# TensorE's program of a four-layer convolution kernel: a loop over images, or every image written out

**Profiler page.** One profiled execution on the slowest core, in us unless ns is written; L12 is line 12 of the kernel. 1 busy time (PEld: TensorE's weight loads), 2 busy tenths in 40 slices (PEclk: granted clock), 3 DMA queues, 4 the chain that ended last, 5 costly groups with the idle time before them and its releaser, 6 DMA issues.

```text
span 3254.1 us, 124192 instructions
## 1 busy us (share of the span) xinstructions
PE 2823.7 (87%) x51470; PEld 1249.6 (38%) x51470; DVE 1487.4 (46%) x2696; ACT 1161.9 (36%) x1147; POOL 683.9 (21%) x2122
## 2 busy tenths in 40 slices
PE   1999869998699986999869998799987999879997
PEld 0354423343235542334324553233532335324443
DVE  5544345544455444554344544454534545345441
ACT  0432334423334333333333333333333333433334
POOL 2221212212122121221212222122121221212211
PEclk9999889999899998999889998899998999989999
DMA  7767488764877658777587675876758767687645
GB/s 262 211 189 194 150 322 208 194 189 164 314 193 206 201 181 300 186 191 211 191 285 184 184 227 196 276 184 180 222 226 261 185 177 207 265 247 185 168 125 209
DMA packets 115312, 687.57 MB, mean 211 GB/s; under 512 B 30976, under 2 KB 31616, under 8 KB 34048
## 3 DMA queue, kind: packets, MB, share of 16 engines
q0 software_dynamic: 56320, 339.54, 34.8%
q1 hardware_dynamic: 58368, 339.40, 34.0%
HBM read 136.95 MB, written 134.49 MB: 83 GB/s over the span
## 4 chain that ended last, share of the span: by engine, by line
PE 82%; DMA 7%; issue 6%; DVE 3%; ACT 1%; POOL 1%; DVEq 0%; SPq 0%; another core or an unknown queue 0%; ACTq 0%; POOLq 0%
PE psum L879 69%; PE psum L908 11%; DMA out<-image 5%; DMA image<-x 2%; ACT image L543 1%; DVE stats L652 1%; ACT image L519 1%; PE psum L925 0%; POOL root L372 0%; PE psum L1007 0%; PE psum L982 0%; DMA image<-image 0%; DVE square_w L746 0%; POOL image L448 0%; DVE agg L682 0%
## 5 line engine op out<-in xcount | busy, mean ns | idle before, releaser
L879 PE MATMUL psum<-image,square_w 64*32 64x512 f32 x40960 | 2270.3, 601 | 95.9 <-issue 55.8
L879 PEld LDWEIGHTS psum<-image,square_w 64*32 64x32 f32 x40960 | 1019.7, 108 | 1305.5 <-issue 1255.5
L527 ACT ACTIVATE image<-psum,square_offset 128x1024 f32<-128x1024 f32 x720 | 803.8, 1116 | 1513.1 <-PE psum L879 1328.0
L639 DVE BATCH_NORM_STATS2 stats<-image 128x6 f32<-128x512 f32 x720 | 499.4, 694 | 1073.6 <-ACT image L527 1067.4
L908 PE MATMUL psum<-image,diagonal_w 64*32 64x512 f32 x8192 | 502.2, 633 | 103.7 <-issue 75.0
L411 POOL DMA_DIRECT2D image<-image x360 | 177.7, 494 | 1590.9 <-PE psum L879 858.9
L640 DVE BATCH_NORM_STATS2 stats<-image 128x6 f32<-128x512 f32 x720 | 487.0, 676 | 0.0
L622 DVE BATCH_NORM_STATS2 raw_stats<-image 128x6 f32<-128x512 f32 x512 | 315.4, 680 | 340.0 <-DMA image<-x 326.4
L543 ACT ACTIVATE image<-psum,offset 128x1024 f32<-128x1024 f32 x232 | 251.3, 1113 | 372.0 <-DMA out<-image 154.6
L908 PEld LDWEIGHTS psum<-image,diagonal_w 64*32 64x32 f32 x8192 | 171.6, 111 | 406.6 <-issue 406.0
L413 POOL DMA_DIRECT2D image<-image x360 | 176.4, 490 | 20.4 <-issue 18.2
(11 more groups left out here) (88 smaller groups left out, 576.1 us busy)
## 6 DMA issues: line engine op xcount, KB each, us to landing
image<-image SPq DMA_DIRECT2D x752, 259.0 KB, 5.2
image<-image POOLq DMA_DIRECT2D x744, 259.0 KB, 5.2
image<-x POOLq DMA_DIRECT2D x128, 1036.0 KB, 11.0
out<-image SPq DMA_DIRECT2D x128, 1024.0 KB, 12.2
image<-image SPq DMA_DIRECT2D x16, 194.2 KB, 5.4
image<-image POOLq DMA_DIRECT2D x16, 194.2 KB, 4.2
image<-image POOLq DMA_DIRECT2D x32, 64.8 KB, 4.6
image<-image SPq DMA_DIRECT2D x16, 64.8 KB, 6.3
```

The source lines that it names most:

```text
L527: nc.scalar.activation(image[:, u, 2 * m:2 * m + 2, at:at + W], psum[:, n % 4, :, :], ACT.Identity, bias=square_offset[:, :], scale=1.0).t ...
L639: nc.vector.bn_stats(stats[:, u, 2 * m, :], image[:, u, 2 * m, at:at + W])
L879: last = nc.tensor.matmul(psum[Q * cg:Q * cg + Q, n % 4, h, :], *p[t], start=(t == 0), stop=(t == taps(layer) - 1), tile_position=(SIDE * ...
```

**Starting point.**

| what | value |
|---|---|
| measured, median of three | 3256.6 us |
| profiled execution, its time and its span | 3256.17 us, 3254.1 us |
| TensorE matmul busy | 2823.7 us, 87% of the span |
| VectorE, ScalarE, GpSimd busy | 46%, 36%, 21% |
| mean granted TensorE clock | 0.943 |
| chain that ended last | PE 82%, DMA 7%, issue 6%, DVE 3% |
| instruction DMA queues q8 and q14 | 7.05 MB and 1.59 MB |
| TensorE at the second image: flat matmuls, then big matmuls | 468.57 us for 0.50 us, then from 474.90 us |
| its first semaphore instruction of that image (L1040) | at 474.2 us |
| first 64 big matmuls of that image | 6.45 us |
| granted clock in 469 to 475, 475 to 485, 480 to 500 us | 0.50, 0.72, 0.99 |
| DMA share in 418 to 444 us (stores of image 0, loads of image 1) | 1.01 |
| shifted rows of unit 3 issued for the second image | from 483.77 us |
| steady square halves: one ScalarE eviction begins every | 2.58 us |
| an ALU instruction and a semaphore instruction of TensorE's queue | 32 ns, 51 ns |

**Computes.**

```python
# x: (8, 16, 512, 512) float32
def _gn(v, G=8, eps=1e-5):
    B_, C_, H_, W_ = v.shape
    g = v.reshape(B_, G, C_ // G, H_, W_)
    m = jnp.mean(g, axis=(2, 3, 4), keepdims=True)
    s = jnp.var(g, axis=(2, 3, 4), keepdims=True)
    return ((g - m) / jnp.sqrt(s + eps)).reshape(v.shape)
...
def _L0_conv_ref(x, w_experts, bias, fc_w, fc_b):
    pooled = x.mean(axis=(2, 3))
    routing = jax.nn.softmax(pooled @ fc_w.T + fc_b, axis=1)
    kernels = jnp.einsum('bn,noihw->boihw', routing, w_experts)
    xp = jnp.pad(x, ((0, 0), (0, 0), (1, 1), (1, 1)), mode='reflect')
...
def _L3_conv_ref(x, filter_w):
    k = filter_w.shape[-1]
    kernel = filter_w[..., :, None] * jnp.eye(k, dtype=filter_w.dtype)
...
x = x + _L0_conv_ref(_gn(x), L0_conv_w_experts, L0_conv_bias, L0_conv_fc_w, L0_conv_fc_b)
x = x + _L1_conv_ref(_gn(x), L1_conv_weight)
x = x + _L2_conv_ref(_gn(x), L2_conv_weight)
x = x + _L3_conv_ref(_gn(x), L3_conv_filter_w)
```

**Modification.** TensorE's `Fori` over the images becomes a Python loop, so that its program holds eight copies of the body, one behind the other. With `img` known at build time each wait is on a constant; the register that held the level and the wait on `filled` that stood between are gone. The programs of the other engines keep their loops. Matmuls, their order, the semaphores and their levels are the same.

```diff
--- before
+++ after
@@ square_half @@
 
                 n = 2 * u + m
                 if n >= 4:
-                    level = pe.to_reg(evict_level(img, layer, n - 4))
-                    pe.wait_ge(filled, 1)
-                    pe.wait_ge(evicted, level)
+                    pe.wait_ge(evicted, evict_level(img, layer, n - 4))
                 if m == 0:
-                    level = pe.to_reg(padded_level(img, layer, u + 1))
-                    pe.wait_ge(filled, 1)
-                    pe.wait_ge(padded[layer], level)
-                    level = pe.to_reg(square_level(img, layer, u))
-                    pe.wait_ge(filled, 1)
-                    pe.wait_ge(lower_in[ring_of(u)], level)
-                    level = pe.to_reg(square_level(img, layer, u))
-                    pe.wait_ge(filled, 1)
-                    pe.wait_ge(upper_in[ring_of(u)], level)
+                    pe.wait_ge(padded[layer], padded_level(img, layer, u + 1))
+                    pe.wait_ge(lower_in[ring_of(u)], square_level(img, layer, u))
+                    pe.wait_ge(upper_in[ring_of(u)], square_level(img, layer, u))
                     if u == UNITS - 1:
-                        level = pe.to_reg(capture_level(img, layer, 0))
-                        pe.wait_ge(filled, 1)
-                        pe.wait_ge(capture_lower, level)
-                        level = pe.to_reg(capture_level(img, layer, 1))
-                        pe.wait_ge(filled, 1)
-                        pe.wait_ge(capture_upper, level)
+                        pe.wait_ge(capture_lower, capture_level(img, layer, 0))
+                        pe.wait_ge(capture_upper, capture_level(img, layer, 1))
                 streams = []
                 for j in range(2):
                     for s in range(2):
@@ edge_columns @@
 
             def edge_columns(img):
 
-                level = pe.to_reg(img + 1)
-                pe.wait_ge(filled, 1)
-                pe.wait_ge(offset_done, level)
-                level = pe.to_reg(img * UNITS + UNITS)
-                pe.wait_ge(filled, 1)
-                pe.wait_ge(padded[LAST], level)
+                pe.wait_ge(offset_done, img + 1)
+                pe.wait_ge(padded[LAST], img * UNITS + UNITS)
                 inner = {(0, 0): (0, 15), (0, 1): (1, 14), (1, 0): (0, 15), (1, 1): (0, 14)}
                 single = {(0, 0): 15, (0, 1): 15, (1, 0): 15, (1, 1): 14}
                 for i, (m, b) in enumerate(inner):
...
@@ diagonal_half @@
                 u = ORDER[turn]
                 crosses = (u, m) in ((0, 0), (UNITS - 1, 1))
                 if n >= TURNS:
-                    level = pe.to_reg(out_level(img, n - TURNS))
-                    pe.wait_ge(filled, 1)
-                    pe.wait_ge(out_done, level)
-                level = pe.to_reg(img * UNITS + min(n + 2 if n < 2 else 3 + turn - m, UNITS))
-                pe.wait_ge(filled, 1)
-                pe.wait_ge(padded[LAST], level)
+                    pe.wait_ge(out_done, out_level(img, n - TURNS))
+                pe.wait_ge(padded[LAST], img * UNITS + min(n + 2 if n < 2 else 3 + turn - m, UNITS))
                 last = diagonal_matmuls(n, 0)
                 if crosses:
                     last.then_inc(sides_done, 1)
-                    level = pe.to_reg(img * 3 + 1 + m)
-                    pe.wait_ge(filled, 1)
-                    pe.wait_ge(sides_done, level)
+                    pe.wait_ge(sides_done, img * 3 + 1 + m)
                 last = diagonal_matmuls(n, 1)
                 last.then_inc(conv_done, 1)
...
@@ the program @@
             routing_logits(0)
             pe.wait_ge(weights_done, 1)
             flat_square(0)
-            with pe.Fori(0, N_IMG) as img:
-                level = pe.to_reg(out_level(img, -1))
-                pe.wait_ge(filled, 1)
-                pe.wait_ge(out_done, level)
+            for img in range(N_IMG):
+                pe.wait_ge(out_done, out_level(img, -1))
                 for layer in range(LAST):
                     if layer > 0:
-                        level = pe.to_reg(evict_level(img, layer - 1, HALVES - 1))
-                        pe.wait_ge(filled, 1)
-                        pe.wait_ge(evicted, level)
+                        pe.wait_ge(evicted, evict_level(img, layer - 1, HALVES - 1))
                         moments(img, layer)
-                        level = pe.to_reg(layer_level(img, layer))
-                        pe.wait_ge(filled, 1)
-                        pe.wait_ge(weights_done, level)
+                        pe.wait_ge(weights_done, layer_level(img, layer))
                     for u in range(UNITS):
                         if u == 1:
-                            level = pe.to_reg(square_layers(img, layer))
-                            pe.wait_ge(filled, 1)
-                            pe.wait_ge(square_offset_done, level)
+                            pe.wait_ge(square_offset_done, square_layers(img, layer))
                         square_half(img, layer, u, 0)
                         if layer > 0 and u == 0:
                             flat_square(layer)
                         square_half(img, layer, u, 1)
-                level = pe.to_reg(evict_level(img, LAST - 1, HALVES - 1))
-                pe.wait_ge(filled, 1)
-                pe.wait_ge(evicted, level)
+                pe.wait_ge(evicted, evict_level(img, LAST - 1, HALVES - 1))
                 moments(img, LAST)
-                level = pe.to_reg(layer_level(img, LAST))
-                pe.wait_ge(filled, 1)
-                pe.wait_ge(weights_done, level)
+                pe.wait_ge(weights_done, layer_level(img, LAST))
                 for n in range(HALVES):
                     diagonal_half(img, n)
                     if n == 0:
...
                 raw_group_mean(img + 1)
                 variance(img + 1)
                 routing_logits(img + 1)
-                level = pe.to_reg(layer_level(img + 1, 0))
-                pe.wait_ge(filled, 1)
-                pe.wait_ge(weights_done, level)
+                pe.wait_ge(weights_done, layer_level(img + 1, 0))
                 flat_square(0)
```

More of the change, by code:

```diff
@@ L946, in edge_columns @@
                 last.then_inc(sides_done, 1)
-                level = pe.to_reg(img * 3 + 3)
-                pe.wait_ge(filled, 1)
-                pe.wait_ge(sides_done, level)
+                pe.wait_ge(sides_done, img * 3 + 3)
                 for m, u in ((0, 0), (1, UNITS - 1)):
@@ L998, in moments @@
             def moments(img, layer):
-                level = pe.to_reg(square_layers(img, layer - 1))
-                pe.wait_ge(filled, 1)
-                pe.wait_ge(early_done, level)
+                pe.wait_ge(early_done, square_layers(img, layer - 1))
                 nc.tensor.matmul(moments_ps, group_avg[:, WHOLE, :], early_agg[:, :], start=True, stop=False, skip_group_check=True)
-                level = pe.to_reg(layer_level(img, layer))
-                pe.wait_ge(filled, 1)
-                pe.wait_ge(agg_done, level)
+                pe.wait_ge(agg_done, layer_level(img, layer))
                 nc.tensor.matmul(moments_ps, group_avg[:, LAST_PART, :], agg[:, :], start=False, stop=True, skip_group_check=True).then_inc(mean_done, 1)
             def raw_group_mean(c):
-                level = pe.to_reg(layer_level(c, 0))
-                pe.wait_ge(filled, 1)
-                pe.wait_ge(agg_done, level)
+                pe.wait_ge(agg_done, layer_level(c, 0))
                 nc.tensor.matmul(raw_mean_ps, group_avg[:, WHOLE, :], agg[:, 0:1], start=True, stop=True).then_inc(mean_done, 1)
             def variance(c):
-                level = pe.to_reg(c + 1)
-                pe.wait_ge(filled, 1)
-                pe.wait_ge(var_p_done, level)
+                pe.wait_ge(var_p_done, c + 1)
                 nc.tensor.matmul(var_ps, group_avg[:, WHOLE, :], var_p[:, :], start=True, stop=True).then_inc(var_done, 1)
             def routing_logits(c):
-                level = pe.to_reg(c + 1)
-                pe.wait_ge(filled, 1)
-                pe.wait_ge(zed_done, level)
+                pe.wait_ge(zed_done, c + 1)
                 nc.tensor.matmul(logit_ps, ones[:, :], zed[:, :], start=True, stop=True).then_inc(logit_done, 1)
```

**Predicted.** TensorE, busy for 87% of the span, was taken to bound the kernel where the change acts. The sum was 3256.6 - 43 = 3213.6, given as 3214 us, as a little may be lost to late helpers; range 3202 to 3228.

**Outcome.** Faster: a run takes 2.4% less time than it did.

The changed kernel takes 3177.4 us (median of six runs, 3173.6 to 3185.6) against 3259.9 us: a ratio of 0.9755, 95% interval 0.9741 to 0.9769, some 80 us. The profiled execution has a span of 3177.6 us, against 3254.1 before. Matmuls, evictions, statistics and data moved are the same; L867 is L879 of before, L896 L908, L913 L925, L958 L982, L977 L1003, L979 L1007 and L984 L1014.

What follows compares the result with a forecast made beforehand.

Steps and rivals of the forecast that it cites:

- The jumps: At the seven turns of TensorE's image loop: the loop's head is fetched anew; removing the jumps saves 43 us.
- The register instructions: On TensorE, 32 to 51 ns each: they run ahead of the array, so removing them gives nothing.
- The gap at the edge matmuls: After the edge matmuls, about 3 us an image: stays; tied to loop or registers, up to 24 us more, unlikely.
- The clock behind it: In the first 5 us of an image: half clock stays, since TensorE still idles nearly 10 us before it.
- The stores take back: In the stage of stores: it stays bound by the DMA queues; no size given.

**Why the prediction missed: the turns were right, the register waits and the edge gaps were put at nothing.**

**The main cause.** The change takes away two things of similar weight. Without the loop, TensorE no longer jumps back at seven turns: with two turns of four images instead of eight turns, registers and waits as they were, the kernel took 3213.4 us, ratio 0.9889 (0.9871 to 0.9907), and with eight loops of one turn, none jumping back, 3211.3 us, ratio 0.9879 (0.9862 to 0.9895). Then, with the far jumps already gone, levels written into the waits as constants, without the second wait, give the rest, 34 us by the medians and 40 by the ratios: 3177.4 us, ratio 0.9755 (0.9741 to 0.9769). By stages of the profiled executions 43.2 of 76.5 us lie in the turns with layer 0, 16.3 in layers 1 and 2, and 17.3 in layer 3.

**The jumps: right.** The prediction took the 5.83, 6.94, 5.85, 6.85, 7.08, 7.36 and 4.68 us between the last flat matmul and the first big one of an image for the refetch of the loop's head and gave 43 us for them. Turn and layer 0 together became 43.2 us shorter. (Part was taken back there: behind four of the turns TensorE now waits for shifted rows, 7.4 us in all against 0.6 before.) The instruction queue shows the fetching; in the stretch of 469 to 480 us at the first turn of the kernel before:

```profile
q8 instruction: 3, 0.05, 1.6%
```

and in 461 to 472 us of the changed kernel:

```profile
q8 instruction: 1, 0.02, 0.7%
```

Three blocks of 16 KB, at 471.75, 474.84 and 478.19 us by the trace, stand against one; the first big matmul, at 474.90 us, comes behind the first of them. A forward jump to the next instruction made no such gap: 0.77 us from the flat matmuls to the big ones, against 0.37 to 0.56 with the same register waits and no jump. The loop's turns fetched some two blocks each in addition to the text that is run: 430 blocks for 417.4 blocks of instructions before, 419 for 417.3 with one turn left, 406 for 406.3 after. The Trainium skill, "Runtime: NRT & Kernel Launch", section "Instruction fetch mechanics", says that instructions are fetched in sequence in blocks of 16 KiB and that a branch to a target outside the window must wait for a fetch. The traces agree: 16,384 bytes a block, 4.3 to 9.6 us a far jump over all runs, some 0.3 us at most for a near one.

**The register instructions: the step that failed.** The prediction said that they run ahead of the array and give nothing, since in the square layers matmuls follow each other without a break. That is true there: with constant levels in 216 waits of an image in the square layers, layers 1 and 2 took 1695.0 us, against 1697.1 with registers in all waits and 1677.6 in the changed kernel. But TensorE stands at some twenty waits an image (178 waits of over 0.15 us in the changed kernel), and there the sequencer, which runs the queue instructions, stands too: what lies between the release and the matmul is run afterwards. The chain of the kernel before, end of layer 0 and start of layer 1 of image 1:

```profile
563.52 0.14 issue
563.66 0.37 PE psum L1007 x2
...
566.31 0.33 DVE square_w L746
566.64 0.39 issue
567.04 5.30 PE psum L879 x42
```

The changed kernel at the same place:

```profile
549.52 0.04 issue
...
552.25 0.33 DVE square_w L746
552.58 0.04 issue
```

0.10 us are saved ahead of each small matmul and 0.35 us ahead of the first big one of layers 1 and 2; the start of layer 3 has 0.28 us in both kernels. Seven hand-offs of 0.10 and two of 0.35 us an image are 1.4 us, or 11 us over eight images (an estimate from these rows).

The trace shows what lay in between. Before, behind the wait on the weights of layer 1 come one register and two semaphore instructions (32, 51 and 51 ns) and then the weight load; after, the weight load carries that wait itself. With a MOVE and a semaphore instruction for each level three MOVE and three further semaphore instructions lie there, and it takes 0.72 us; with constants, but the last of them waited for by a semaphore instruction just ahead of the load, it takes 0.09 us.

In the diagonal stage, where TensorE and ScalarE wait for each other in a ring, the waits give nothing that shows. Two halves begin each 4.93 us in image 1 of the kernel before:

```profile
831.20 3.67 PE L908 MATMUL psum<-image,diagonal_w 64*32 64x512 f32 x64 [1.26 <-issue]
836.13 3.67 PE L908 MATMUL psum<-image,diagonal_w 64*32 64x512 f32 x64 [1.25 <-issue]
```

and each 4.93 us after:

```profile
818.46 3.67 PE L896 MATMUL psum<-image,diagonal_w 64*32 64x512 f32 x64 [1.27 <-ACT image L543]
823.39 3.67 PE L896 MATMUL psum<-image,diagonal_w 64*32 64x512 f32 x64 [1.27 <-ACT image L543]
```

The hand-offs were there to be read before: 0.14 us of "issue" stood between VectorE's result and each small TensorE matmul that waited for it, against some 0.1 us from one engine to another elsewhere, and 0.39 us ahead of the first matmul of a layer. The prediction looked at the stretches where nobody waits.

**The gap at the edge matmuls: judged unlikely, and it went.** The prediction kept the 3.06 us, eight times, and held it unlikely that they were tied to registers or loop. They are tied to the loop and to what the waits are made of. 160 edge matmuls with their weight loads are 320 instructions in 1.8 us, and the gaps of well over 1 us stand where a border of 256 instructions falls late into the burst or just behind it. In image 0 of the kernel before the instruction queue moved a block from 397.82 to 398.78 us, inside the gap. Counted over TensorE's instructions in the changed kernel, the five images that keep a gap of 0.4 us or more there have it at instruction numbers that leave 193 when divided by 256; the gap of the first image of the kernel before leaves 192. A loop puts the border at the same place in each image, here behind the 145th edge matmul. Shifting the text of the kernel before by 104 instructions (208 added waits, two to an instruction) took all eight gaps away and 0.29% of the time (ratio 0.9971, 0.9960 to 0.9983, about 9 us). In straight text the border wanders. Where it falls late, the gap was shorter in the changed kernel: 1.68 us behind the 135th matmul, against 2.91 us behind the 135th in straight text with register waits at this stage, and 2.72 us behind the 155th with constants and a second wait ahead of each.

| kernel | first edge matmul to the end of the last, by image, us | granted clock 0.5 within 20 us of the first, sum, us |
|---|---|---|
| before | 5.19, 5.16, 5.16, 5.11, 5.12, 5.15, 5.12, 5.08 | 37.4 |
| before, shifted by 104 instructions | 1.88, 2.12, 2.09, 2.15, 1.92, 2.18, 2.07, 1.96 | 0 |
| two turns of four images | 5.05, 4.53, 2.07, 1.88, 5.08, 5.14, 2.11, 1.89 | 17.0 |
| after | 1.77, 2.41, 1.77, 3.38, 1.77, 1.88, 1.77, 3.65 | 6.8 |

**The clock behind it: not in the sum.** The prediction counted half clock only at the turns. The last column shows it behind the edge gaps too; in windows of 4 us from 400 us on, after the gap that ended at 400.21 us (us, busy times, then the granted clock as third number from the right):

```profile
400.00:404.00 4.00, 3.73 (x48) 1.27 (x55) 0.00 (x0) 0.86 (x4) 1.13 (x2) 0.50 0.40 93
404.00:408.00 4.00, 4.00 (x72) 1.35 (x64) 1.02 (x2) 2.23 (x2) 0.55 (x2) 0.81 1.01 419
```

A clock of 0.50 is 1.2 of 2.4 GHz. Over the whole span, busy time at half clock falls from 218.9 to 161.2 us; at half speed these 57.7 us hold 28.9 us of work. 36.0 of the 57.7 us lie in layer 3, where the edge gaps are. In layers 1 and 2 it falls by 18.9 us, worth 9.5 us, so that shorter hand-offs and the clock together make up the 16.3 us there. That shorter hand-offs caused the clock's part was not isolated.

**The stores take back: right in kind.** The prediction held the stage of stores bound by the DMA queues. With the shift of 104 instructions the bursts became 24.7 us shorter and 37.4 us less ran at half clock, yet layer 3 gained 15.8 us and the kernel 9 (in its profile layer 0 with the turns was 8.5 us longer, which was not followed up). In the changed kernel layer 3 gains 17.3 us, and the wait for the statistics of the next image's pixels grows from 70.2 to 83.0 us (65.7 and 66.1 of it ahead of the first image, so from 4.5 to 16.9 between images): TensorE comes to the end of the stage earlier and waits there for loads.

How the 80 us split can't be said to the microsecond, as the parts overlap in the clock and in the stores. What the runs give in order, by their ratios to the kernel before timed beside each: 39 us without the far jumps (some edge gaps move away with them, and MOVE instructions take back some 5), 27 us more by constants in place of registers, 14 us more by leaving out the second wait. Each of these steps also moved the borders in the text, and so the edge gaps.

**What to carry to other kernels.**

Look for "issue" ahead of an engine's first instruction behind a release: some tenths of a microsecond, repeated at each hand-off, are queue instructions between the wait and the work, and they count only where the engine stands. A far jump back on the engine that bounds the kernel can cost several microseconds a turn (4.3 to 9.6 here); look whether a wait covers it. A dense burst of tiny instructions can outrun the fetching of text; where a gap returns at the same instruction in each turn, shift the text before changing the work.

**What the runs showed of the hardware that was not expected.**

- Waits added where TensorE idles anyway moved a gap within each image. 80 of them, which became 40 instructions, moved it from behind the 145th to behind the 126th edge matmul and made it 3.33 to 3.64 us long; 208, which became 104, removed it. The Trainium skill, "Runtime: NRT & Kernel Launch", section "Instruction fetch mechanics", says that crossing such a border is mostly hidden. In the square layers the trace agrees (1.6 us of unexplained waits over the whole changed kernel); in a burst of 320 instructions in 1.8 us it cost up to 3.64 us.
- A gap of 3.06 us was followed by 3.4 or 6.8 us at a granted clock of 0.5 in every image of the kernel before, while the same stretch stayed at 1.0 in all eight images once a shift of the text had removed the gap. The tie is not strict: with constants in the steady waits alone, one image had 3.4 us at 0.5 without a gap of 0.3 us.
- A level that is known when the program is built, but is put into a register, leaves a MOVE for each wait (2,571) and made the starts of layers 1 and 2 slower (0.72 us) than levels computed from the image number (0.39 us).
- Where a constant level is waited for alone, the weight load carries the wait (1,092 loads) and the matmul starts 0.04 us behind the release; with the wait in a semaphore instruction ahead it was 0.14 us at the small matmuls and 0.09 us at a layer's first.
